# The recurrence of an AdaLN and MoE kernel in logarithms, and the high parts of the shared weights on another engine

### Which function is being tuned?

```python
forget_gate = sigmoid(x @ W_f.T + b_f); input_gate = sigmoid(x @ W_i.T + b_i)
gate_sum = forget_gate + input_gate + EPS
forget_norm = forget_gate / gate_sum; input_norm = input_gate / gate_sum
new_info = input_norm * (x @ W_h.T + b_h)
log_cumprod = cumsum(log(forget_norm + EPS), axis=1)
padded = concatenate([zeros, log_cumprod], axis=1)
scaling = exp(log_cumprod[:, -1:, :] - padded[:, :-1, :])
hidden = cumsum(scaling * new_info, axis=1) + exp(log_cumprod) * initial_hidden[:, None, :]
...
out = swiglu(hidden, shared) + sum over the top 2 experts of weight * swiglu(hidden, expert)
x = x + out
```

### Which lines change?

Instead of dividing by the gate sum, ScalarE takes the logarithms of the forget gate (with its epsilon) and of the sum, and VectorE runs their difference as a sum, forward and backward; ScalarE's exp turns both into the products, and the negated logarithm of the sum into its reciprocal. The steps go by feature half inside a batch. GpSimd multiplies the candidate by the input gate and by the reciprocal. The high parts of the shared weights move from GpSimd to ScalarE. TensorE's eighth step (`recurrence(7)`) goes behind `turn_rows(0)` and the logits of batch 0. For batch 1 the sums stand in tiles 0 and 1, the logarithms and reciprocals behind tile 1, the running sums in tiles 2 and 3, the exponentials behind tile 3, and the rest in tiles 4 and 5.

```diff
+HALVES = SEQ // BLK
+
+
+def rec_at(n):
+
+    batch, r = divmod(n, DC * HALVES)
+    c, half = divmod(r, HALVES)
+    return batch * HALVES + half, c
...
+SUMS = {0: (4, 5), 1: (6, 7)}
+LOGS, EXPS = 1, 3
+SCANS = (2, 3)
+TERMS = (4, 5)
...
-            def shared_high(units):
-                pool.wait_ge(wscale_ready, 1)
-                for n in units:
-                    src, hi, _ = unit_views(SHARED_SLOT, n)
-                    pool.wait_ge(low_done, n + 1)
-                    G.tensor_scalar(hi, src, wscale[:, n % 2:n % 2 + 1], 0.0, ALU.mult, ALU.add).then_inc(high_done, 1)
-
-
-            for n in range(1, NB * DC + 1):
-                b, c = divmod(n - 1, DC)
-                t = slice(b * BLK, (b + 1) * BLK)
-                pool.wait_ge(inv_ready, n)
-                G.tensor_tensor(fgate[:, c, t], fgate[:, c, t], gsum(b, c), ALU.mult).then_inc(rec_step, 1)
-                G.tensor_tensor(igate[:, c, t], igate[:, c, t], gsum(b, c), ALU.mult).then_inc(rec_step, 1)
-                pool.wait_ge(rec_step, 2 * n - 1)
-                G.tensor_scalar(fgate[:, c, t], fgate[:, c, t], EPS, 1.0, ALU.add, ALU.mult).then_inc(decay_ready, 1)
-                pool.wait_ge(rec_step, 2 * n)
-                G.tensor_tensor(igate[:, c, t], igate[:, c, t], cand[:, c, t], ALU.mult).then_inc(info_ready, 1)
-                if 2 <= n <= 4:
-                    shared_high(((0, 1), (2, 3), range(4, UNITS))[n - 2])
+            def times_inverse(batch, c):
+
+                m = batch * DC + c
+                t = slice(batch * SEQ, (batch + 1) * SEQ)
+                pool.wait_ge(scaled, HALVES * (m + 1))
+                pool.wait_ge(inv_ready, m + 1)
+                G.tensor_tensor(cand[:, c, t], cand[:, c, t], igate[:, c, t], ALU.mult).then_inc(info_ready, 1)
+
+            for batch in range(BATCH):
+                for c in range(DC):
+                    m = batch * DC + c
+                    for n in (HALVES * m + 1, HALVES * m + 2):
+                        b, _ = rec_at(n - 1)
+                        t = slice(b * BLK, (b + 1) * BLK)
+                        pool.wait_ge(gates_done, n)
+                        G.tensor_tensor(cand[:, c, t], cand[:, c, t], igate[:, c, t], ALU.mult).then_inc(scaled, 1)
+                    if batch == 0:
+                        times_inverse(batch, c)
...
-                if k == 4:
-
-                    pool.wait_ge(terms_ready, 1)
-                    G.tensor_tensor(hT[:, 0, SEQ:2 * SEQ], hT[:, 0, SEQ:2 * SEQ], cand[:, 0, SEQ:2 * SEQ], ALU.add)\
-                        .then_inc(hid_ready, 1)
+                if k in (2, 3):
+                    times_inverse(1, k - 2)
...
-            for n in range(NB * DC):
-                gates(n)
...
+            def logs(batch, c):
+
+                t = slice(batch * SEQ, (batch + 1) * SEQ)
+                act.wait_ge(sums_done, HALVES * (batch * DC + c + 1))
+                A(fgate[:, c, t], fgate[:, c, t], ACT.Ln)
+                A(gsum_whole(batch, c), gsum_whole(batch, c), ACT.Ln).then_inc(logs_ready, 1)
+
+            def inverse(batch, c):
+
+                t = slice(batch * SEQ, (batch + 1) * SEQ)
+                m = batch * DC + c + 1
+                act.wait_ge(logs_ready, m)
+                act.wait_ge(scaled, HALVES * m)
+                A(igate[:, c, t], gsum_whole(batch, c), ACT.Exp, scale=-1.0).then_inc(inv_ready, 1)
+
+            def exps(batch, c):
+
+                t = slice(batch * SEQ, (batch + 1) * SEQ)
+                m = batch * DC + c
+                act.wait_ge(logs_run, 2 * m + 1)
+                A(hT[:, c, t], hT[:, c, t], ACT.Exp).then_inc(exps_ready, 1)
+                act.wait_ge(logs_run, 2 * m + 2)
+                A(fgate[:, c, t], fgate[:, c, t], ACT.Exp).then_inc(exps_ready, 1)
+
+            def weight_high(slot, v, units):
+                act.wait_ge(wscale_ready, v + 1)
+                for n in units:
+                    src, hi, _ = unit_views(slot, n)
+                    act.wait_ge(low_done, v * UNITS + n + 1)
+                    A(hi, src, ACT.Copy, scale=wscale[:, n % 2:n % 2 + 1]).then_inc(high_done, 1)
...
+            for n in range(2):
+                gates(n)
+                drain_x1r(n)
+            weight_high(SHARED_SLOT, 0, (0,))
+            logs(0, 0)
+            gates(2)
+            drain_x1r(2)
+            weight_high(SHARED_SLOT, 0, (1,))
+            inverse(0, 0)
+            gates(3)
+            drain_x1r(3)
+            logs(0, 1)
+            exps(0, 0)
+            inverse(0, 1)
+            weight_high(SHARED_SLOT, 0, (2,))
+            gates(4)
+            drain_x1r(4)
+            weight_high(SHARED_SLOT, 0, (3,))
+            exps(0, 1)
+            weight_high(SHARED_SLOT, 0, (4, 5))
+            for n in (5, 6):
+                gates(n)
+                drain_x1r(n)
+            weight_high(SHARED_SLOT, 0, (6, 7))
             drain_rows(0)
+            gates(7)
+            drain_x1r(7)
             drain_rows(4)
...
+                if k == LOGS:
+                    for c in range(DC):
+                        logs(1, c)
+                    for c in range(DC):
+                        inverse(1, c)
+                if k == EXPS:
+                    for c in range(DC):
+                        exps(1, c)
...
-            def add_gates(b, c):
+            def add_gates(n):
+
+                b, c = rec_at(n)
                 t = slice(b * BLK, (b + 1) * BLK)
-                n = DC * b + c + 1
-                dve.wait_ge(gates_done, n)
+                dve.wait_ge(gates_done, n + 1)
                 then(V.scalar_tensor_tensor(gsum(b, c), fgate[:, c, t], EPS, igate[:, c, t], ALU.add, ALU.add))
-
-            def invert_sum(b, c):
-                V.reciprocal(gsum(b, c), gsum(b, c)).then_inc(inv_ready, 1)
-
-            def gate_sum(b, c):
-                add_gates(b, c)
-                invert_sum(b, c)
-
-            def recur_first(bb, c):
-
-                t = slice(bb * SEQ, (bb + 1) * SEQ)
-                dve.wait_ge(decay_ready, DC * (bb + 1) * (SEQ // BLK))
-                f = fgate[:, c, t]
-                V.tensor_tensor_scan(hT[:, c, t], f, f, cond[:, c, bb:bb + 1], ALU.mult, ALU.bypass)
-
-            def recur_rest(bb, c, pool_adds=False):
-
-                t = slice(bb * SEQ, (bb + 1) * SEQ)
-                f = fgate[:, c, t]
-                dve.wait_ge(info_ready, DC * (bb + 1) * (SEQ // BLK))
-                suffix = cand[:, c, t]
-                then(V.tensor_tensor_scan(suffix[:, ::-1], f[:, ::-1], f[:, ::-1], 1.0, ALU.mult, ALU.bypass))
-                i = igate[:, c, t]
-                then(V.tensor_tensor(i, i, suffix, ALU.mult))
-                ins = V.tensor_tensor_scan(suffix, i, i, 0.0, ALU.add, ALU.bypass)
-                if pool_adds:
-                    ins.then_inc(terms_ready, 1)
-                else:
-                    then(ins)
-                    V.tensor_tensor(hT[:, c, t], hT[:, c, t], suffix, ALU.add).then_inc(hid_ready, 1)
-
-            def recur(bb, c):
-                recur_first(bb, c)
-                recur_rest(bb, c)
+                V.scalar_tensor_tensor(fgate[:, c, t], gsum(b, c), EPS, fgate[:, c, t], ALU.mult, ALU.add)\
+                    .then_inc(sums_done, 1)
+
+            def run_logs(batch, c):
+
+                t = slice(batch * SEQ, (batch + 1) * SEQ)
+                dve.wait_ge(logs_ready, batch * DC + c + 1)
+                V.tensor_tensor_scan(hT[:, c, t], fgate[:, c, t], gsum_whole(batch, c), 0.0, ALU.add, ALU.subtract)\
+                    .then_inc(logs_run, 1)
+
+            def run_logs_back(batch, c):
+
+                t = slice(batch * SEQ, (batch + 1) * SEQ)
+                dve.wait_ge(logs_run, 2 * (batch * DC + c) + 1)
+                back = fgate[:, c, t][:, ::-1]
+                V.tensor_tensor_scan(back, back, gsum_whole(batch, c)[:, ::-1], 0.0, ALU.add, ALU.subtract)\
+                    .then_inc(logs_run, 1)
+
+            def sum_terms(batch, c):
+
+                t = slice(batch * SEQ, (batch + 1) * SEQ)
+                m = batch * DC + c
+                dve.wait_ge(info_ready, m + 1)
+                dve.wait_ge(exps_ready, 2 * m + 2)
+                i = cand[:, c, t]
+                then(V.tensor_tensor(i, i, fgate[:, c, t], ALU.mult))
+                then(V.tensor_tensor_scan(fgate[:, c, t], i, i, 0.0, ALU.add, ALU.bypass))
+                V.scalar_tensor_tensor(hT[:, c, t], hT[:, c, t], cond[:, c, batch:batch + 1], fgate[:, c, t], ALU.mult,
+                                       ALU.add).then_inc(hid_ready, 1)
...
                 dve.wait_ge(logits_done, half + 1)
+                dve.wait_ge(rec_done, NB * DC)
...
-            gate_sum(0, 0)
+            add_gates(0)
             weight_scales(0)
-            gate_sum(0, 1)
-            gate_sum(1, 0)
-            low_halves(SHARED_SLOT, 0, range(0, 2))
-            gate_sum(1, 1)
-            low_halves(SHARED_SLOT, 0, range(2, 3))
-            recur(0, 0)
```

(64 more changed lines are left out.)

### Where does the old version spend its time?

One profiled execution on the slowest core, in us unless ns is written; L12 is line 12 of the kernel. 1 busy time (PEld: TensorE's weight loads), 2 busy tenths in 40 slices (PEclk: granted clock), 3 DMA queues, 4 the chain that ended last, 5 costly groups with the idle time before them and its releaser, 6 DMA issues.

```text
span 711.0 us, 12837 instructions
## 1 busy us (share of the span) xinstructions
PE 625.3 (88%) x3790; PEld 393.6 (55%) x3791; DVE 531.0 (75%) x1057; ACT 398.3 (56%) x593; POOL 217.8 (31%) x237
## 2 busy tenths in 40 slices
PE   5696989928997698799299999999999999999985
PEld 2342434406564565466166666666666666666653
DVE  2898988698798969889257979787887978633340
ACT  2698924411663254556065666666666666666661
POOL 2060004931267301477613222222222222211221
PEclk9898999975999689999599999999999999999997
DMA  8980023100001541122582634211121121111111
GB/s 292 369 285 0 1 90 123 45 30 1 1 1 15 179 179 15 46 91 69 153 316 46 205 72 155 37 30 30 30 37 30 30 37 30 30 30 30 15 15 23
DMA packets 26556, 57.09 MB, mean 80 GB/s; under 512 B 3072, under 2 KB 22784, under 8 KB 25120
## 3 DMA queue, kind: packets, MB, share of 16 engines
q1 hardware_dynamic: 16864, 45.01, 17.9%
q0 software_dynamic: 9664, 11.74, 10.5%
HBM read 37.45 MB, written 19.29 MB: 80 GB/s over the span
## 4 chain that ended last, share of the span: by engine, by line
PE 55%; DVE 20%; POOL 10%; issue 7%; DMA 5%; ACT 2%; POOLq 0%; DVEq 0%; SPq 0%; ACTq 0%
PE ps L1287 26%; PE ps L1310 13%; PE ps L1321 5%; POOL moved_rows L552 5%; PE ps L1210 4%; DMA out_rows<-yb,idx 4%; PE ps L1184 2%; PE ps L1261 2%; DVE weight_slots L912 2%; DVE weight_slots L829 2%; DVE weight_slots L901 2%; DVE h_T L1088 1%; DVE weight_slots L920 1%; DVE weight_slots L825 1%; DVE work L1065 1%
## 5 line engine op out<-in xcount | busy, mean ns | idle before, releaser
L1287 PE MATMUL ps<-weight_slots,xT 128*128 (+1 forms) x1344 | 281.8, 365 | 4.8 <-ACT xT L658 2.4
L1287 PEld LDWEIGHTS ps<-weight_slots,xT 128*128 128x128 f16 x1344 | 131.4, 98 | 135.9 <-issue 6.1
L524 POOL DMA_INDIRECT out_rows<-yb,idx x56 | 94.3, 1683 | 310.0 <-ACT yb L654 230.8
L1310 PE MATMUL ps<-weight_slots,h_T 128*128 (+1 forms) x1176 | 146.2, 282 | 16.2 <-DVE h_T L1091 16.2
L1310 PEld LDWEIGHTS ps<-weight_slots,h_T 128*128 128x128 f16 x1176 | 115.8, 101 | 34.9 <-DVE h_T L1091 11.2
L1065 DVE TENSOR_TENSOR work<-work,ps 128x938 f32<-128x938 f32 x56 | 63.0, 1124 | 62.7 <-PE ps L1287 59.0
L649 ACT ACTIVATE work<-work 128x938 f32<-128x938 f32 x56 | 55.2, 986 | 61.4 <-DVE work L1065 61.4
L1088 DVE TENSOR_TENSOR h_T<-ps,h_T 128x896 f16<-128x896 f32 x56 | 60.8, 1085 | 28.6 <-ACT h_T L662 27.5
L658 ACT ACTIVATE xT<-ps 128x512 f16<-128x512 f16 x57 | 34.0, 597 | 81.7 <-PE ps L1278 79.7
L851 DVE SCALAR_TENSOR_TENSOR weight_slots<-weight_slots,wscale (+2 forms) x63 | 65.2, 1037 | 11.0 <-POOL weight_slots L501 4.3
L662 ACT ACTIVATE h_T<-ps 128x1024 f16<-128x1024 f32 x56 | 57.3, 1023 | 19.0 <-PE ps L1321 18.0
(11 more groups left out here) (193 smaller groups left out, 713.3 us busy)
## 6 DMA issues: line engine op xcount, KB each, us to landing
weight_slots<-in_experts SPq DMA_DIRECT2D x9, 2900.0 KB, 10.6
moved_rows<-weight_slots SPq DMA_DIRECT2D x1, 5330.0 KB, 30.3
xin<-moved_rows SPq DMA_DIRECT2D x41, 130.0 KB, 2.1
weight_slots<-in_x_t SPq DMA_DIRECT2D x4, 512.0 KB, 7.3
out_rows<-work SPq DMA_DIRECT2D x16, 128.0 KB, 1.8
weight_slots<-in_w_in_t SPq DMA_DIRECT2D x1, 1024.0 KB, 10.4
weight_slots<-in_w_out SPq DMA_DIRECT2D x1, 1024.0 KB, 11.0
out_rows<-yb,idx POOLq DMA_INDIRECT x56, 3.8
```

What stands on the lines that cost most here:

```text
L524: G.indirect_dma_start(out, bass.IndirectOffsetOnAxis(ap=idx[:, u:u + 1], axis=0), yb[:, u, :], None, compute_op=ALU.add).then_inc(added, 16)
L1287: ins = M(bank(2 * which + b, 0, HALF), xT[:, part, c, :], Wh[:, bass.ds(at + (a + low * I + b * HALF), HALF)], start=(c == 0 and part == ...
L1310: M(bank(6, 0, D), h_T[:, part, c, :], Wh[:, bass.ds(at + (a + low * DU), D)], start=(c == 0 and part == 0 and low == 0), stop=False)
```

### What were the times without the change?

| | |
|---|---|
| median of 3 runs | 710.6 us (708.73 to 710.79) |
| the profiled execution | 712.73 us, span 711.0 us |
| busy in the span | PE 625.3 us (88%), DVE 531.0 (75%), ACT 398.3 (56%), POOL 217.8 (31%) |
| PE, 95 to 140 us / 140 to 173 us (batch 0) | 43.75 of 45.00 us, clock 1.00 / 16.98 of 33.00 us, clock 0.67 |
| PE, 187 to 211 us (shared tiles 2 to 4) | 24.00 of 24.00 us, clock 1.00 |
| PE, 211 to 240 us (shared tiles 4 to 6) | 19.59 of 29.00 us, clock 0.94 |
| ACT, 187 to 211 us | 15.80 of 24.00 us |
| recurrence products (line 1245) | 42.5 us in 8 steps |

### What was predicted before the run?

The prediction took batch 0's VectorE and GpSimd work, with TensorE idle, to bound the first stretch, and full TensorE in tiles 2 to 4 the second. About -1 and +4 to +5 us gave 713.5 us, range 705 to 721.

### Did it help?

Run time went up by 1.3%.

The changed kernel takes 720.89 us (median of 4 runs, 720.35 to 721.33) where the kernel before takes 710.69: ratio 1.0132, interval 1.0094 to 1.017, so about 10 us slower. The profiled executions have spans of 719.0 and 711.0 us, so the two traces account for 8.0 us of it; the execution profiled of the kernel before, at 712.73 us, is the slowest of its four.

What follows compares the result with a forecast made beforehand.

Steps and rivals of the forecast that it cites:

- -1 ahead of the tiles: First stretch, batch 0 through transposes and logits to the shared expert: earlier rows against the moved recurrence step, about -1 us.
- Batch 0's rows at about 155 us: End of batch 0 on VectorE: hidden rows at about 155 us, 6.4 us earlier, despite nine ScalarE table loads, 11.5 us.
- The eighth step behind the logits, about 7 us: Behind batch 0's logits: the moved recurrence step gives back 5.3 us of products plus drains, about 7 us.
- a clock that gives 1 to 2 us back: First tile of the shared expert: a warmer TensorE clock may return 1 to 2 us.
- Nothing to gain in tiles 2 to 4: Second stretch: TensorE is already full in tiles 2 to 4, so removing reciprocals there buys nothing.
- The tiles: +4 to +5 us: Second stretch, shared expert tiles: about 14 us added by ScalarE work and late products, 9.4 of waits removed; +4 to +5.
- Idle of 8 and 5 us: TensorE waits behind ScalarE's work: about 8 us idle behind tile 1, about 5 us behind tile 3.
- The stated way to be faster: Log and exp share a table, dropping two loads; VectorE, free of GpSimd's traffic, brings batch 0's rows to 150 us: 706 us.

### Why was the prediction right in direction and too small?

**The main cause.** The kernel became about 10 us slower (1.0132, interval 1.0094 to 1.017) because two pieces of work stand on its chain and hold it up. ScalarE's logarithm and exponential work for batch 1 stands between the tiles of the shared expert, 9.8 us behind tile 1 and 6.5 us behind tile 3, ahead of the silu that the tile chain needs; and the eighth recurrence step stands alone behind the router logits, 10.2 us with its drains. With batch 1 alone put back to reciprocals the kernel took 710.8 us, with the eighth step alone put back 712.6 us, with both 707.0 us, against 720.9 changed and 710.7 to 711.0 before. So of the change the part that is left, batch 0 in logarithms with the high parts on ScalarE, is worth 3.9 us, and the two pieces cost 13.9 us. For the eighth step the place is shown to be the cause, since nothing else was put back. For batch 1 the arithmetic was put back together with its place; that the place costs, and not the amount of ScalarE's work, is argued from TensorE's waits behind the two stretches (7.91 and 3.52 us) and not shown.

**The number.** 713.5 us was forecast, in a range of 705 to 721; 720.9 lies in it by 0.1 us, which is luck. The forecast added 3 to 4 us: -1 ahead of the tiles and +4 to +5 in them. The traces have +3.8 and +6.0, and 1.7 us less behind the tiles, most of it in batch 1's logits (5.49 us in place of 7.00).

**Batch 0's rows at about 155 us: right.** The prediction laid out ScalarE's and VectorE's lists with 1.28 us for a table load and counted nine loads. The trace has nine, of 1.28 us each, and VectorE ends the rows at 155.7 us where it ended them at 161.4. The Trainium skill, "ScalarE: Activation LUTs", section "What ACT_TABLE_LOAD costs", gives about 1283 ns for the load instruction; the trace after agrees, 1283 ns mean. The Trainium skill adds in that section about 1380 ns of drain, 2.66 us for each switch; the trace does not agree, since a switch took 1.28 to 1.30 us in all.

**The eighth step behind the logits, about 7 us, and a clock that gives 1 to 2 us back: the term that failed.** From the end of the logits to the next transposes it took 10.2 us. The first tile's products took 7.51 us against 7.22, so nothing came back there; only the transposes ahead of them gained 0.7 us. The sum for this stretch was -1 us and it is +3.8 (+3.0 without the 0.7 us that came from ahead of it). The twelve products of the step took 7.82 us at a granted clock of 0.69; with the step put back they took 5.32 at 1.00. I priced them at the mean of the page before, 5.3 us a step, which comes from a stretch at 1.00. But TensorE stood idle for 7.9 us from 135.7, ran the seventh step at a granted clock of 0.72, stood idle again, and ran the logits at 0.50; the trace before had the same logits at 0.50 and the first tile's products at 0.68, and the step was to be priced by such rows. ScalarE's drains took another 2.5 us, where the forecast had under 2. Put back ahead of the transposes, the step costs less: they start 4.5 us later (160.4 us against 155.9), in place of 10.2 us lost behind the logits, and the logits gain too: 6.14 us with both pieces undone, 3.64 us in the profiled run with the step alone put back, against 6.83.

**Nothing to gain in tiles 2 to 4: right.** TensorE was busy 24.00 of 24.00 us there before, so taking the 3.35 us reciprocals off VectorE could bring nothing. With batch 1 put back to reciprocals TensorE was full there again, 24.91 of 24.91 us.

**The tiles: +4 to +5 us, measured +6.0.** Idle of 8 and 5 us was forecast behind the two stretches of ScalarE work; it was 7.91 and 3.52 us. Two things were missed. The products behind each idle stretch ran at granted clocks of 0.67 and 0.60 and took 5.2 us more; that is off the chain, since with products that nobody reads put into the waits the clock stayed at 1.00, the 24 products took 4.97 us each time, and the kernel's time did not fall (723.8 us). And one backward scan on VectorE took 4.86 us in place of 2.28 while GpSimd multiplied (start, duration, engine, line, operation):

```profile
213.21 2.94 POOL L527 TENSOR_TENSOR weight_slots<-weight_slots 128x1024 f32<-128x1024 f32 x1
213.44 4.86 DVE L999 TENSOR_TENSOR_SCAN weight_slots<-weight_slots 128x1024 f32<-128x1024 f32 x1
218.22 1.10 DVE L1151 TENSOR_TENSOR work<-work,ps 128x938 f32<-128x938 f32 x1
```

Tile 3's product with up (L1151) starts only behind the scan, though TensorE's products for it end at 216.1 us; so up to 2.1 us of the 6.0 may be this scan's, which no run tries. The Trainium skill, "SBUF — State Buffer", section "SBUF: two separate sides", says that a VectorE operation with two inputs in SBUF and a GpSimd operation that reads SBUF share a pair of ports, which the one that starts first holds until it ends; the trace agrees in kind, since GpSimd's 2.94 us product began 0.23 us ahead of that scan. For this scan no run takes the product away. At the end of batch 0 one does: with batch 1 put back to reciprocals GpSimd's products for it are gone from there, and a scan took 2.29 us in place of 3.25, the last step 1.28 in place of 2.11.

**The stated way to be faster: its parts did not come.** Log and exp did not share a table: where exp follows log with nothing between, the trace has a load of 1.28 us. And VectorE was not free of GpSimd's traffic, as the last step's 2.11 us show: batch 0's rows came at 155.7 us and not at 150.

**What stays open.** How the 3.9 us that are left divide between batch 0's logarithms and the high parts on ScalarE was not tried, nor the single pieces of ScalarE's work between the tiles, nor the same work in smaller pieces; by the trace the loads are 3.8 of the 9.8 us and 2.6 of the 6.5 us. The two traces account for 8.0 of the 10.2 us between the medians; the execution profiled of the kernel before was 2.0 us over its median.

### What carries over to other kernels?

An engine with a third of its time idle has it in pieces between the steps of a chain. ScalarE was busy 15.80 of 24.00 us in tiles 2 to 4 before the change, and still 9.8 us put there in one piece made TensorE wait 7.91 us. Ask where in the engine's list a long piece stands, and what the next instruction behind it releases. A step taken out of a wait and put behind it is paid in full, and at the clock that the wait has left: 10.2 us here, where it had delayed the next step by 4.5. When a change moves and rewrites at once, undo the moves alone first.

### What did the runs show of the hardware that was not expected?

- The 32 small products of the logits (8 columns each) took 6.83 us at a granted clock of 0.50 and 3.64 us at 0.99, with the weight load busy all the time in both: these loads follow the clock nearly in full.
- The same lead-in gave different clocks: with the eighth step put back, the logits ran at 0.99 in one profiled kernel (3.64 us) and at 0.56 in another (6.14 us), both behind a step at 1.00 and an idle time of about 1.5 us. The ten executions of the first spread from 708.3 us (mean granted clock 0.945) to 716.2 us (0.938); whether the logits make this spread was not traced.
- Switching a table cost 1.28 to 1.30 us in all, with the next pass right behind the load (205.96 + 1.28, next pass at 207.26).
- VectorE's instructions took longer where GpSimd ran a product beside them: scans of 1024 elements 4.86 and 3.25 us in place of 2.28 and 2.29, the last step of batch 0's rows 2.11 us in place of 1.28.
